# ScalarE's order of copies, interleaved Q products and a three-pass output projection in a cross-attention kernel

## The chip, the cores and the metric

The kernel runs on the 8 cores of one Trainium2 chip, one sequence of the batch on each core, with no exchange between them. The metric is the device time of the slowest core in microseconds. Before the change the median of three runs is 108.57 us (108.51 to 108.78).

## What is computed

One block of cross-attention and a feed-forward part, for each of 8 sequences of 256 tokens with 512 features, all in fp32 (16 heads of 32 features, inner width 2048):

```python
x = layer_norm(hidden_states, ln1_w, ln1_b)
q = x @ q_w + q_b;  k = ctx @ k_w + k_b;  v = ctx @ v_w + v_b      # per head
attn = softmax(where(mask, q @ k.T / sqrt(32), min))
hidden = (attn @ v) @ cproj_w + cproj_b + hidden_states
y = gelu(layer_norm(hidden, ln2_w, ln2_b) @ fc_w + fc_b)
return hidden + y @ proj_w + proj_b
```

## The kernel before

Each engine has one program written out by hand, and they meet in counting semaphores; the order of the work on an engine is the order of its calls. The context and most weights are used in a split form: a high part rounded to fp32r, and a low part, the fp32 value minus the high part. A product is then three fp32r passes (high by high, high by low, low by high; `three_passes`, L671 to L673, and L855 to L857 in the second matrix of the feed-forward part). ScalarE makes the high parts, VectorE or GpSimd the low ones. A product of unsplit fp32 operands is one call, for example the output projection c at L806.

The attention is done in 8 units (`UNITS`): two tiles t of 128 query tokens, and four groups g of four heads. For each unit u:

- TensorE `scores(u)` (L745): four heads side by side into banks 0 to 3, in three passes.
- VectorE `scores_out(u)` (L505): scale, mask and the row's negated maximum, from PSUM into `probs`.
- ScalarE `exps(u)` (L351): four exponentials with their sums.
- TensorE `transpose_probs(u)` (L771), eight transposes in two pairs of heads. ScalarE copies the first pair out (`copy_probs_t`, L358), VectorE the second (L512).
- VectorE `invert_sums(u)` (L517, L519): reciprocals, and a copy that spreads them over 128 columns. TensorE `spread_inverse(u)` (L757) transposes it, ScalarE `copy_inverse(u)` (L365) takes it out.
- TensorE `probs_values(u)` (L792), VectorE `scale_attention(u)` (L525), TensorE `project_c` (L806), which adds four units up in bank 7. VectorE `hidden(t)` (L530) adds the residual, and the statistics of the second normalisation follow (`y_stats`, `layer_moments`, L484 to L492, and `norm_y_out`, L495).

TensorE's loop holds, for u = 1 to 6: scores u+1, values u-1, transposes u, c of u-2, inverses u. Before the loop it does scores 0 and 1, the transposes of unit 0, V (`project_v`, L723 to L725) and then Q2 and Q3, the Q products of groups 2 and 3 (`project_q`, three passes, into banks 6 and 7). ScalarE's loop holds four exponentials of u+1, the copy of probs of u, the copy of the inverses of u, and in two rounds the high part of a weight tile (`tile_high`, L385). VectorE's loop holds two scores of u+1, the scaling of u-1, the other two scores, the copy of probs of u, and the reciprocals of u+1.

GpSimd makes low parts of weights (`tile_low`, L308), and ahead of them adds the bias of c to the residual (L317). The sync engine issues all loads. The feed-forward weights are 32 tiles of 256 KB (`STREAM`); the first 17 (`OWN`) have places of their own, the next ten take the places of the attention's weights once these are used (the queue waits for K, Q and V), and the last five those of the first tiles.

Of the kernel before, what the change touches and what calls it, by code (L numbers as in the profile page):

```python
# [17 lines left out]
fp32 = mybir.dt.float32  # L18
# [6 lines left out]
P = 128  # L25
# [11 lines left out]
FT = INNER // P  # L37
UNITS = QT * G
SCALE = float(np.float32(1.0 / np.sqrt(np.float32(HD))))
EPS = 1e-5  # L40
# [21 lines left out]

OWN = 17


def build(nc, x, ctx_t, mask, cols_in, rows_in, wq, wk, wv, wc, fc, proj, out):
    es = ExitStack()
    with es:
# [21 lines left out]
        y_hi, y_lo = [sb(n, [P, KT, LQ], fp32r, o) for n, o in zip(("y_hi", "y_lo"), xy)]  # L90
        ctx_sb = sb("ctx_sb", [P, KT, LK], fp32)
        ctx_hi, ctx_lo = [sb(n, [P, KT, LK], fp32r) for n in ("ctx_hi", "ctx_lo")]
        q_hi, q_lo, k_hi, k_lo = [sb(n, [P, G, LQ], fp32r) for n in ("q_hi", "q_lo", "k_hi", "k_lo")]
# [3 lines left out]
        inv_wide = sb("inv_wide", [P, 2, GH, HD], fp32)  # L97
        att = sb("att", [P, QT, G, P], fp32)
        h_hi, h_lo = [sb(n, [P, 4, LQ], fp32r) for n in ("h_hi", "h_lo")]
# [37 lines left out]
        wv_hi = sb("wv_hi", [P, KT, D], fp32r, w_at[3])  # L137
        wc_sb = sb("wc_sb", [P, KT, D], fp32)
        places = [(at(TILE), at(TILE)) for _ in range(OWN)]
        for here in w_at:  # L140
# [22 lines left out]
        K_BANK = (4, 5, 6, 7)  # L163
        Q_BANK = (4, 5, 6, 7)
        V_BANK = 7
# [10 lines left out]
            scores_mm scores_taken probs_made sums_inverted inv_spread inv_tr inv_copied probs_tr probs_t_act probs_t_dve  # L176
            pv_mm att_made c_mm cb_added hidden_made
            ln2_stats ln2_mv ln2_var ln2_rstd y_normed y_tr y_aff_act y_aff_dve y_split_hi y_split_lo
# [101 lines left out]
        def _(pool):  # L280
# [35 lines left out]
            for t in range(QT):  # L316
                pool.tensor_tensor(res[:, t, :], res[:, t, :], c_bias, ALU.add).then_inc(s["cb_added"], 1)  # L317
            tile_low(EARLY)
            tile_low(EARLY + 1)
# [18 lines left out]
        def _(act):  # L338
# [16 lines left out]
            def copy_probs_t(u, pair):  # L355
                act.wait_ge(s["probs_tr"], u * 2 + pair + 1)
                need(act, "pv_mm", u - 1)
                act.activation(probs_t[:, u % 2, 2 * pair:2 * pair + 2],  # L358
                               psum[:, PT_BANKS[pair], :].rearrange("p (h c q) -> p h c q", h=2, c=KC),
                               ACT.Copy).then_inc(s["probs_t_act"], 1)  # L360

            def copy_inverse(u):
# [80 lines left out]
            copy_probs_t(0, 0)  # L443
            copy_inverse(0)
            q_high(2)
            q_high(3)
            for u in range(1, UNITS - 1):
                exps(u + 1, range(GH))
                copy_probs_t(u, 0)
                copy_inverse(u)  # L450
                if 2 <= u < 4:
                    tile_high(EARLY + u - 2)
# [22 lines left out]
        def _(dve):  # L475
# [45 lines left out]
            def scale_attention(u):  # L521
                t, g = unit(u)
                dve.wait_ge(s["pv_mm"], u + 1)
                dve.wait_ge(s["inv_copied"], u + 1)
                dve.tensor_tensor(att[:, t, g, :], psum[:, PV_BANKS[u], 0:P], inv_t[:, u % 2, :], ALU.mult).then_inc(s["att_made"], 1)  # L525

# [90 lines left out]
            copy_values(1)  # L617
            q_low(2)
            q_low(3)
            for u in range(1, UNITS - 1):  # L620
                scores_out(u + 1, range(2))
                scale_attention(u - 1)
                scores_out(u + 1, range(2, GH))
                if u == UNITS - 2:
                    y_stats(0)
                    layer_moments(0, "ln2")
                copy_probs_t(u)
                invert_sums(u + 1)
                if u == UNITS - 3:
                    hidden(0)  # L630
            norm_y_out(0)
            copy_probs_t(UNITS - 1)
# [34 lines left out]
        def _(pe):  # L667
# [23 lines left out]
            def project_q(g):  # L691

                if g < 3:
                    pe.wait_ge(s["k_split_lo"], g + 1)
                else:
                    pe.wait_ge(s["v_copied"], KC)
                if Q_BANK[g] == PV_BANK:
                    pe.wait_ge(s["inv_copied"], 1)
# [30 lines left out]
            def scores(u):  # L729
# [20 lines left out]
            def spread_inverse(u):  # L750

                pe.wait_ge(s["inv_spread"], u + 1)
                if u < UNITS - 1:
                    need(pe, "att_made", u)
# [20 lines left out]
            def probs_values(u):  # L775

                t, g = unit(u)
                if u == 0:
                    pe.wait_ge(s["v_copied"], KC)
                    pe.wait_ge(s["q_split_lo"], G - 1)  # L780

                if u < UNITS - 1:
                    need(pe, "att_made", u)
                    pe.wait_ge(s["inv_copied"], u + 1)
                else:
# [10 lines left out]
            def project_c(t, groups):  # L796


                if t == 0:
                    pe.wait_ge(s["q_split_lo"], G)  # L800
# [3 lines left out]
                pe.wait_ge(s["att_made"], t * G + groups[-1] + 1)  # L804
# [109 lines left out]
            transpose_probs(UNITS - 1)  # L914
# [74 lines left out]
```

## Time and profile before

| What | Value |
|---|---|
| Median of three runs | 108.57 us |
| The profiled execution's own time | 108.52 us |
| Its span (slowest core, first to last instruction) | 106.7 us |
| TensorE busy | 99.4 us (93%) |
| ScalarE busy | 67.2 us (63%) |
| VectorE busy | 61.5 us (58%) |
| GpSimd busy | 42.2 us (40%) |
| Spans of the eight cores | 105.3 to 106.7 us |

The shares are averages over a stage of projections (to 28 us), a stage of attention (to 57 us) and the feed-forward part. Times in the views count from the first instruction of the slowest core. A timeline row has its start, the time that it was busy, the engine and the line. Where instructions follow closely on one engine, the distance between two starts is shorter than the busy time of one, since they overlap; sums are therefore made from starts.

### The profile page before, as it was taken

The page shows a single profiled execution, that of the slowest core. Times are in us where ns is not written, and L with a number is a line of the kernel's source. Part 1 is how long each engine was busy: PE and PEld are TensorE (multiplying, and loading weights), DVE is VectorE, ACT ScalarE, POOL GpSimd, SP SyncE. Part 2 cuts the span into 40 slices and gives each one's busy share as a digit, 9 for nine tenths or more (in the row PEclk, how much of TensorE's full clock was granted, in tenths as well). Part 3 has the DMA queues.
Part 4 walks back from the last instruction along what each step waited for, and adds up shares of the span by engine and source line. Part 5 has one row for each costly group of instructions (what it writes and reads, how often), then busy time and mean ns, then how long its engine had stood idle before and what let it go on. Part 6 is the DMA issues. An engine that isn't in the chain of part 4 may idle for free.

```text
span 106.7 us, 2255 instructions; the slowest of 8 cores (105.3 to 106.7 us)
## 1 busy us (share of the span) xinstructions
PE 99.4 (93%) x791; PEld 82.7 (77%) x791; DVE 61.5 (58%) x178; ACT 67.2 (63%) x179; POOL 42.2 (40%) x40
## 2 busy tenths in 40 slices
PE   6997899999997799999999999999999999999970
PEld 6985877768985665666658899899999999999860
DVE  0215874579438887789857788884564444111450
ACT  5220489877338899886796799996666666333300
POOL 3000519995440031300205139999996444100000
PEclk9999999999999999999999999999999999999999
DMA  3989999999999999830000009710000000000023
GB/s 82 169 223 330 284 328 260 270 355 366 355 290 295 277 315 323 271 120 31 0 6 0 3 28 169 260 41 0 0 0 0 9 0 0 0 0 0 0 81 116
DMA packets 7932, 15.10 MB, mean 141 GB/s; under 512 B 1010, under 2 KB 1266, under 8 KB 7794
## 3 DMA queue, kind: packets, MB, share of 16 engines
q1 hardware_dynamic: 7922, 14.97, 46.5%
q8 instruction: 6, 0.10, 0.4%
q14 instruction: 4, 0.03, 0.1%
HBM read 14.44 MB, written 0.52 MB: 140 GB/s over the span
## 4 chain that ended last, share of the span: by engine, by line
PE 65%; DMA 11%; ACT 9%; SPq 8%; issue 2%; DVE 1%; ACTq 0%; DVEq 0%
DMA wq_sb<-wq 11%; PE psum L673 7%; PE psum L672 7%; PE psum L671 7%; PE psum L855 7%; PE psum L856 7%; PE psum L857 6%; ACT probs L351 6%; PE psum L806 5%; PE psum L837 5%; PE psum L771 5%; PE psum L792 3%; SPq L237 2%; PE psum L745 2%; SPq L231 2%
## 5 line engine op out<-in xcount | busy, mean ns | idle before, releaser
L308 POOL TENSOR_TENSOR w_proj_lo<-w_proj_raw,w_proj_hi 128x512 fp32r<-128x512 f32 x15 | 21.6, 1454 | 20.4 <-ACT w_proj_hi L385 20.4
L351 ACT ACTIVATE probs<-probs,negmax 128x256 f32<-128x256 f32 x32 | 15.9, 498 | 4.1 <-DVE negmax L505 4.1
L546 DVE TENSOR_TENSOR h_lo<-psum,h_hi 128x256 fp32r<-128x256 f32 (+1 forms) x19 | 7.3, 382 | 17.5 <-ACT psum L395 17.2
L394 ACT ACTIVATE h_hi<-psum,cols 128x256 fp32r<-128x256 f32 (+1 forms) x19 | 8.5, 446 | 13.9 <-PE psum L673 12.6
L673 PE MATMUL psum<-y_hi,w_fc_lo 128*128 128x256 f32 x52 | 14.7, 283 | 0.0
L672 PE MATMUL psum<-y_lo,w_fc_hi 128*128 128x256 f32 x52 | 14.7, 283 | 0.0
L671 PE MATMUL psum<-y_hi,w_fc_hi 128*128 128x256 f32 x52 | 14.6, 282 | 0.0
L505 DVE CUSTOM_DVE_ANT_0 probs<-psum,mask_row 128x256 f32<-128x256 f32 x32 | 12.0, 418 | 1.6 <-PE psum L745 1.6
L553 DVE TENSOR_TENSOR w_fc_lo<-w_fc_raw,w_fc_hi 128x512 fp32r<-128x512 f32 x12 | 11.6, 967 | 1.8 <-ACT w_fc_hi L385 0.8
L855 PE MATMUL psum<-w_proj_hi,h_hi 128*128 128x512 f32 x30 | 12.1, 403 | 0.0
L856 PE MATMUL psum<-w_proj_lo,h_hi 128*128 128x512 f32 x30 | 11.8, 394 | 0.0
L857 PE MATMUL psum<-w_proj_hi,h_lo 128*128 128x512 f32 x30 | 11.7, 390 | 0.0
L671 PEld LDWEIGHTS psum<-y_hi,w_fc_hi 128*128 128x128 f32 x52 | 9.9, 190 | 0.6
L672 PEld LDWEIGHTS psum<-y_lo,w_fc_hi 128*128 128x128 f32 x52 | 9.9, 190 | 0.5
L385 ACT ACTIVATE w_proj_hi<-w_proj_raw 128x512 fp32r<-128x512 f32 x16 | 10.1, 637 | 0.0
L673 PEld LDWEIGHTS psum<-y_hi,w_fc_lo 128*128 128x128 f32 x52 | 9.9, 191 | 0.0
L771 PE MATMUL psum<-ident,probs 128*128 128x128 f32 x64 | 8.7, 279 | 0.0
L687 PE MATMUL psum<-ctx_sb,wk_sb 128*128 128x256 f32 x32 | 7.8, 386 | 0.8 <-DMA wk_sb<-wk 0.8
L771 PEld LDWEIGHTS psum<-ident,probs 128*128 128x128 f32 x64 | 6.8, 140 | 2.0 <-issue 1.2
L385 ACT ACTIVATE w_fc_hi<-w_fc_raw 128x512 fp32r<-128x512 f32 x13 | 8.2, 640 | 0.0
L806 PE MATMUL psum<-wc_sb,att 128*128 128x512 f32 x16 | 8.0, 598 | 0.1
L395 ACT ACTIVATE psum<-psum,cols 128x256 f32<-128x256 f32 (+1 forms) x19 | 7.9, 415 | 0.0
(101 smaller groups left out, 201.7 us busy)
## 6 DMA issues: line engine op xcount, KB each, us to landing
w_fc_raw<-fc SPq DMA_DIRECT2D x16, 256.0 KB, 12.7
w_proj_raw<-proj SPq DMA_DIRECT2D x16, 256.0 KB, 12.6
wk_sb<-wk SPq DMA_DIRECT2D x4, 256.0 KB, 5.8
wq_sb<-wq SPq DMA_DIRECT2D x4, 256.0 KB, 10.1
wv_sb<-wv SPq DMA_DIRECT2D x4, 256.0 KB, 8.3
wc_sb<-wc SPq DMA_DIRECT2D x1, 1024.0 KB, 14.8
ctx_sb<-ctx_t SPq DMA_DIRECT2D x2, 256.0 KB, 4.1
res<-x SPq DMA_DIRECT2D x2, 256.0 KB, 6.9
```

The lines of the kernel that those rows point to most:

```text
L308: pool.tensor_tensor(lo[:], raw[:], hi[:].bitcast(fp32), ALU.subtract).then_inc(s["tile_low_pool"], 1)
L351: act.activation(probs[:, u % 2, hh, :], probs[:, u % 2, hh, :], ACT.Exp, bias=negmax[:, u % 2, hh:hh + 1], scale=-1.0, accum_out=sums[:, ...
L385: act.activation(hi[:], raw[:], ACT.Copy).then_inc(s["tile_split_hi"], 1)
L505: dve.tensor_tensor_reduce(out=probs[:, u % 2, hh, :], in0=psum[:, hh, 0:LK], in1=mask_row[:, :], scale=-SCALE, scalar=LARGE, op0=ALU.add, ...
L671: nc.tensor.matmul(bank, a_hi, b_hi, start=(n == 0), stop=False)
L672: nc.tensor.matmul(bank, a_hi, b_lo, start=False, stop=False)
L673: ins = nc.tensor.matmul(bank, a_lo, b_hi, start=False, stop=(n == len(parts) - 1))
L771: ins = nc.tensor.transpose(psum[:, PT_BANKS[pair], col:col + P], probs[:, u % 2, 2 * pair + n, c * P:(c + 1) * P], ident[:, :])
L806: ins = nc.tensor.matmul(psum[:, C_BANK, :], att[:, t, g], wc_sb[:, g], start=(g == 0), stop=(g == G - 1))
L855: nc.tensor.matmul(acc, h_hi[:, i % 4, tokens], hi[:, :], start=(i == 0), stop=False)
L856: nc.tensor.matmul(acc, h_hi[:, i % 4, tokens], lo[:, :], start=False, stop=False)
L857: ins = nc.tensor.matmul(acc, h_lo[:, i % 4, tokens], hi[:, :], start=False, stop=end)
```

## The change

TensorE: Q2 moves to bank 0 and Q3 to bank 4, and between them stand the transposes of unit 1, the values of unit 0 and the scores of unit 2. c of unit 0 is done ahead of scores 3. In the loop the transpose of the inverses stands ahead of c. c of units 1 to 4 (`SPLIT`) is done in three fp32r passes.

ScalarE: the copies of a unit's probs and inverses stand between the second and the third exponential of the next unit. It makes four high parts of wc (128x512 each), two ahead of Q2's copy and two behind it, and the high part of the attention output of units 1 to 4 (128x128 each). VectorE makes the low parts of the latter, and its reciprocals of unit u move from the end of round u-1 to between the two pairs of scores in round u. GpSimd makes the four low parts of wc behind the bias additions. `wc_hi` takes the space of the context's split parts, the attention's high parts that of the context; for `wc_lo`, three places fewer are there for weight tiles (`OWN` 14).

```diff
-OWN = 17
+OWN = 14
+SPLIT = range(1, 5)
-        Q_BANK = (4, 5, 6, 7)
+        Q_BANK = (4, 5, 0, 4)
@@ GpSimd, behind the bias additions
+            for k in range(KT):
+                pool.wait_ge(s["wc_split_hi"], k + 1)
+                pool.tensor_tensor(wc_lo[:, k], wc_sb[:, k], wc_hi[:, k].bitcast(fp32), ALU.subtract).then_inc(s["wc_split_lo"], 1)
@@ ScalarE
+            def attention_high(u):
+                act.wait_ge(s["att_made"], u + 1)
+                act.activation(att_hi[:, u - SPLIT[0], :], att[:, u, :], ACT.Copy).then_inc(s["att_split_hi"], 1)
             copy_inverse(0)
+            copy_inverse(1)
+            act.wait_ge(s["wc_loaded"], 16)
+            act.wait_ge(s["v_mm"], KC)
+            wc_high(0)
+            wc_high(1)
             q_high(2)
+            copy_probs_t(1, 0)
+            wc_high(2)
+            wc_high(3)
+            exps(2, range(2))
             q_high(3)
-            for u in range(1, UNITS - 1):
-                exps(u + 1, range(GH))
+            exps(2, range(2, GH))
+            for u in range(2, UNITS - 1):
+                exps(u + 1, range(2))
                 copy_probs_t(u, 0)
                 copy_inverse(u)
+                if u - 1 in SPLIT:
+                    attention_high(u - 1)
+                exps(u + 1, range(2, GH))
                 if 2 <= u < 4:
                     tile_high(EARLY + u - 2)
@@ VectorE
+            def attention_low(u):
+                n = u - SPLIT[0]
+                dve.wait_ge(s["att_split_hi"], n + 1)
+                dve.tensor_tensor(att_lo[:, n, :], att[:, u, :], att_hi[:, n, :].bitcast(fp32), ALU.subtract).then_inc(s["att_split_lo"], 1)
             q_low(2)
+            copy_probs_t(1)
+            scores_out(2, range(2))
+            scale_attention(0)
+            scores_out(2, range(2, GH))
             q_low(3)
-            for u in range(1, UNITS - 1):
+            scale_attention(1)
+            invert_sums(2)
+            for u in range(2, UNITS - 1):
                 scores_out(u + 1, range(2))
-                scale_attention(u - 1)
+                if u > 2:
+                    scale_attention(u - 1)
+                    invert_sums(u)
                 scores_out(u + 1, range(2, GH))
                 if u == UNITS - 2:
                     y_stats(0)
                     layer_moments(0, "ln2")
                 copy_probs_t(u)
-                invert_sums(u + 1)
+                if u - 1 in SPLIT:
+                    attention_low(u - 1)
                 if u == UNITS - 3:
                     hidden(0)
+            invert_sums(UNITS - 1)
@@ TensorE
                 for g in groups:
-                    ins = nc.tensor.matmul(psum[:, C_BANK, :], att[:, t, g], wc_sb[:, g], start=(g == 0), stop=(g == G - 1))
+                    u = t * G + g
+                    if u in SPLIT:
+                        n = u - SPLIT[0]
+                        pe.wait_ge(s["wc_split_lo"], g + 1)
+                        pe.wait_ge(s["att_split_lo"], n + 1)
+                        nc.tensor.matmul(psum[:, C_BANK, :], att_hi[:, n], wc_hi[:, g], start=(g == 0), stop=False)
+                        nc.tensor.matmul(psum[:, C_BANK, :], att_hi[:, n], wc_lo[:, g], start=False, stop=False)
+                        ins = nc.tensor.matmul(psum[:, C_BANK, :], att_lo[:, n], wc_hi[:, g], start=False, stop=(g == G - 1))
+                    else:
+                        pe.wait_ge(s["att_made"], u + 1)
+                        ins = nc.tensor.matmul(psum[:, C_BANK, :], att[:, u], wc_sb[:, g], start=(g == 0), stop=(g == G - 1))
@@ scores(u): a bank that held a Q product
+                if Q_BANK[g] < GH:
+                    pe.wait_ge(s["q_split_lo"], g + 1)
@@ the order
             spread_inverse(0)
             project_v(1)
+            spread_inverse(1)
             project_q(2)
+            transpose_probs(1)
+            probs_values(0)
+            scores(2)
             project_q(3)
-            for u in range(1, UNITS - 1):
+            probs_values(1)
+            project_c(0, [0])
+            scores(3)
+            transpose_probs(2)
+            spread_inverse(2)
+            for u in range(3, UNITS - 1):
                 scores(u + 1)
                 probs_values(u - 1)
                 transpose_probs(u)
-                if u >= 2:
-                    project_c((u - 2) // G, [(u - 2) % G])
                 spread_inverse(u)
+                project_c((u - 2) // G, [(u - 2) % G])
```

## Rows read from the trace of the kernel before

**Rows 1.** The chain that ended last, shares of the span

```profile
PE 65%; DMA 11%; ACT 9%; SPq 8%; issue 2%; DVE 1%; ACTq 0%; DVEq 0%
```

**Rows 2.** Stage windows: length, PE, PEld, DVE, ACT, POOL busy, clock, DMA

```profile
44.50:47.70 3.20, 3.18 (x40) 2.08 (x39) 2.62 (x12) 2.52 (x10) 0.00 (x0) 1.00 0.41 147
...
65.00:103.00 38.00, 38.00 (x247) 34.63 (x246) 18.45 (x29) 22.43 (x50) 20.67 (x14) 1.00 0.11 28
```

**Rows 3.** Timeline of one round: start, us, engine, line; then VectorE, ScalarE

```profile
41.92 0.64 PE L792 MATMUL psum<-probs_t,values 128*32 128x128 f32 x16 [0.22 <-ACT inv_t L365]
42.50 1.09 PE L771 MATMUL psum<-ident,probs 128*128 128x128 f32 x8
43.42 1.02 PE L806 MATMUL psum<-wc_sb,att 128*128 128x512 f32 x2
44.29 0.27 PE L757 MATMUL psum<-ident,inv_wide 128*128 128x128 f32 x1
44.49 0.39 PE L745 MATMUL psum<-k_hi,q_hi 32*128 32x256 f32 x4
...
45.25 0.42 DVE L505 CUSTOM_DVE_ANT_0 probs<-psum,mask_row 128x256 f32<-128x256 f32 x1 [0.38 <-PE psum L745]
...
45.72 0.51 ACT L351 ACTIVATE probs<-probs,negmax 128x256 f32<-128x256 f32 x1 [0.68 <-DVE negmax L505]
```

**Rows 4.** Timeline, ScalarE: one round's copies; two weight tiles

```profile
39.11 0.51 ACT L351 ACTIVATE probs<-probs,negmax 128x256 f32<-128x256 f32 x1 [0.17 <-DVE negmax L505]
...
41.09 0.57 ACT L358 ACTIVATE probs_t<-psum 128x512 f32<-128x512 f32 x1
...
41.57 0.26 ACT L365 ACTIVATE inv_t<-psum 128x128 f32<-128x128 f32 x1
41.73 0.62 ACT L385 ACTIVATE w_proj_hi<-w_proj_raw 128x512 fp32r<-128x512 f32 x1
...
61.77 1.13 ACT L385 ACTIVATE w_fc_hi<-w_fc_raw 128x512 fp32r<-128x512 f32 x2
```

**Rows 5.** Chain in order of time: start, us; three-pass products 128x512

```profile
60.48 0.23 PE psum L855
...
61.19 0.23 PE psum L855
```

**Rows 6.** Timeline of the stage's front: TensorE, GpSimd, ScalarE, VectorE

```profile
25.20 0.48 PE L723 MATMUL psum<-wv_hi,ctx_hi 128*128 128x512 f32 x1
...
28.06 0.28 PE L671 MATMUL psum<-x_hi,wq_hi 128*128 128x256 f32 x1
...
28.13 2.54 POOL L317 TENSOR_TENSOR res<-res,rows 128x512 f32<-128x512 f32 x2 [2.53 <-DMA rows<-rows]
...
29.69 0.47 ACT L345 ACTIVATE q_hi<-psum,cols 128x256 fp32r<-128x256 f32 x1 [2.13 <-PE psum L673]
...
30.20 0.48 DVE L479 SCALAR_TENSOR_TENSOR q_lo<-psum,cols,q_hi 128x256 fp32r<-128x256 f32 x1 [1.25 <-ACT q_hi L345]
```

**Rows 7.** Timeline: a VectorE copy during a GpSimd subtraction

```profile
20.58 2.53 POOL L299 TENSOR_TENSOR x_lo<-x_aff,x_hi 128x512 fp32r<-128x512 f32 x2
...
22.08 1.11 DVE L519 COPY inv_wide<-inv_sum 128x128 f32<-128x128 f32 x1
```

**Rows 8.** Timeline of the tail: VectorE, then TensorE

```profile
48.18 0.68 DVE L530 TENSOR_TENSOR res<-psum,res 128x512 f32<-128x512 f32 x1
...
48.78 0.41 DVE L505 CUSTOM_DVE_ANT_0 probs<-psum,mask_row 128x256 f32<-128x256 f32 x1
...
51.98 0.17 DVE L517 RECIPROCAL inv_sum<-sums 128x4 f32<-128x4 f32 x1
...
52.32 0.54 DVE L495 TENSOR_SCALAR normed<-res,mv,rstd 128x512 f32<-128x512 f32 x1
...
54.72 1.95 PE L806 MATMUL psum<-wc_sb,att 128*128 128x512 f32 x4
```

**Rows 9.** Timeline, ScalarE: the split of a late weight tile

```profile
80.17 0.63 ACT L385 ACTIVATE w_fc_hi<-w_fc_raw 128x512 fp32r<-128x512 f32 x1
```

More of the change, by code:

```diff
@@ L90, in build @@
         y_hi, y_lo = [sb(n, [P, KT, LQ], fp32r, o) for n, o in zip(("y_hi", "y_lo"), xy)]
-        ctx_sb = sb("ctx_sb", [P, KT, LK], fp32)
-        ctx_hi, ctx_lo = [sb(n, [P, KT, LK], fp32r) for n in ("ctx_hi", "ctx_lo")]
+        ctx_at = [at(KT * LK * 4) for _ in range(3)]
+        ctx_sb = sb("ctx_sb", [P, KT, LK], fp32, ctx_at[0])
+        ctx_hi, ctx_lo = [sb(n, [P, KT, LK], fp32r, o) for n, o in zip(("ctx_hi", "ctx_lo"), ctx_at[1:])]
         q_hi, q_lo, k_hi, k_lo = [sb(n, [P, G, LQ], fp32r) for n in ("q_hi", "q_lo", "k_hi", "k_lo")]
@@ L97, in build @@
         inv_wide = sb("inv_wide", [P, 2, GH, HD], fp32)
-        att = sb("att", [P, QT, G, P], fp32)
+        att = sb("att", [P, UNITS, P], fp32)
+        att_hi, att_lo = [sb(n, [P, len(SPLIT), P], fp32r, o) for n, o in (("att_hi", ctx_at[0]), ("att_lo", None))]
         h_hi, h_lo = [sb(n, [P, 4, LQ], fp32r) for n in ("h_hi", "h_lo")]
@@ L138, in build @@
         wc_sb = sb("wc_sb", [P, KT, D], fp32)
+        wc_hi, wc_lo = [sb(n, [P, KT, D], fp32r, o) for n, o in (("wc_hi", ctx_at[1]), ("wc_lo", None))]
         places = [(at(TILE), at(TILE)) for _ in range(OWN)]
@@ L176, in build @@
             scores_mm scores_taken probs_made sums_inverted inv_spread inv_tr inv_copied probs_tr probs_t_act probs_t_dve
-            pv_mm att_made c_mm cb_added hidden_made
+            pv_mm att_made att_split_hi att_split_lo wc_split_hi wc_split_lo c_mm cb_added hidden_made
             ln2_stats ln2_mv ln2_var ln2_rstd y_normed y_tr y_aff_act y_aff_dve y_split_hi y_split_lo
@@ L444, in _, with wc_high @@
             copy_inverse(0)
+            def wc_high(k):
+                act.activation(wc_hi[:, k], wc_sb[:, k], ACT.Copy).then_inc(s["wc_split_hi"], 1)
+            copy_inverse(1)
[3 more added lines that the diff above has]
+            wc_high(1)
             q_high(2)
+            copy_probs_t(1, 0)
+            wc_high(2)
+            wc_high(3)
+            exps(2, range(2))
             q_high(3)
-            for u in range(1, UNITS - 1):
-                exps(u + 1, range(GH))
+            exps(2, range(2, GH))
+            for u in range(2, UNITS - 1):
+                exps(u + 1, range(2))
                 copy_probs_t(u, 0)
                 copy_inverse(u)
+                if u - 1 in SPLIT:
+                    attention_high(u - 1)
+                exps(u + 1, range(2, GH))
                 if 2 <= u < 4:
@@ L521, in scale_attention @@
             def scale_attention(u):
-                t, g = unit(u)
                 dve.wait_ge(s["pv_mm"], u + 1)
                 dve.wait_ge(s["inv_copied"], u + 1)
-                dve.tensor_tensor(att[:, t, g, :], psum[:, PV_BANKS[u], 0:P], inv_t[:, u % 2, :], ALU.mult).then_inc(s["att_made"], 1)
+                dve.tensor_tensor(att[:, u, :], psum[:, PV_BANKS[u], 0:P], inv_t[:, u % 2, :], ALU.mult).then_inc(s["att_made"], 1)
+            def attention_low(u):
+                n = u - SPLIT[0]
+                dve.wait_ge(s["att_split_hi"], n + 1)
+                dve.tensor_tensor(att_lo[:, n, :], att[:, u, :], att_hi[:, n, :].bitcast(fp32), ALU.subtract).then_inc(s["att_split_lo"], 1)
             def hidden(t):
@@ L691, in project_q @@
             def project_q(g):
-                if g < 3:
+                if g < 2:
                     pe.wait_ge(s["k_split_lo"], g + 1)
-                else:
-                    pe.wait_ge(s["v_copied"], KC)
-                if Q_BANK[g] == PV_BANK:
-                    pe.wait_ge(s["inv_copied"], 1)
+                elif g == 2:
+                    pe.wait_ge(s["scores_taken"], 2 * GH)
+                else:
+                    pe.wait_ge(s["probs_t_act"], 2)
                 out_q = psum[:, Q_BANK[g], 0:LQ]
@@ L752, in spread_inverse @@
                 pe.wait_ge(s["inv_spread"], u + 1)
-                if u < UNITS - 1:
+                if u == 1:
+                    pe.wait_ge(s["inv_copied"], 1)
+                elif u < UNITS - 1:
                     need(pe, "att_made", u)
@@ L779, in probs_values @@
                     pe.wait_ge(s["v_copied"], KC)
-                    pe.wait_ge(s["q_split_lo"], G - 1)
                 if u < UNITS - 1:
                     need(pe, "att_made", u)
-                    pe.wait_ge(s["inv_copied"], u + 1)
+                    pe.wait_ge(s["inv_copied"], max(u + 1, 2))
                 else:
@@ L799, in project_c @@
                 if t == 0:
-                    pe.wait_ge(s["q_split_lo"], G)
+                    pe.wait_ge(s["v_copied"], KC)
                 else:
@@ L803, in project_c @@
                 pe.wait_ge(s["wc_loaded"], 16)
-                pe.wait_ge(s["att_made"], t * G + groups[-1] + 1)
                 for g in groups:
-                    ins = nc.tensor.matmul(psum[:, C_BANK, :], att[:, t, g], wc_sb[:, g], start=(g == 0), stop=(g == G - 1))
+                    u = t * G + g
[9 more added lines that the diff above has]
+                        ins = nc.tensor.matmul(psum[:, C_BANK, :], att[:, u], wc_sb[:, g], start=(g == 0), stop=(g == G - 1))
                 if groups[-1] == G - 1:
```

## The prediction

> **What bounds the kernel now.** I read the chain of work that ended last first. TensorE holds 65% of it and ScalarE 9% [rows 1]. In the stage table the feed-forward part, from 65 us on, has TensorE busy for 38.00 of 38.00 us at full clock [rows 2]. Nothing of that part is edited apart from the places of some weight tiles, so it can only be moved as a block. What is at stake lies between 25 and 57 us. There, one round (one unit of four heads) on TensorE is: probs times values at 41.92, transposes at 42.50, output projection c at 43.42, transpose of the inverses at 44.29, next scores at 44.49 [rows 3]. VectorE takes the scores 0.76 us after they start, and the first exponential follows 0.47 us later [rows 3]. ScalarE has four exponentials (39.11 to 41.09, 1.98 us), a copy of transposed probs (0.48) and a copy of the inverses (0.16) in a row, and only then may probs times values run [rows 4]. So TensorE and ScalarE hand over to each other once a round, and TensorE waited 0.22 us for that copy [rows 3].
>
> **The front of the stage.** The V product of the second half starts at 25.20, Q2 behind it at 28.06, so V takes 2.86 us [rows 6]. New order, by the spacing of the rows: inverses of unit 1 (0.20) to 28.26, Q2 (12 products, 1.43: its first one at 28.06, the copy of the result at 29.69 [rows 6]) to 29.69, transposes of unit 1 (0.92) to 30.61, values of unit 0 (0.58) to 31.20. Scores 2 now also wait for Q2's low part, because Q2 sits in a scores bank: high at 28.26 + 1.63 = 29.89, low 0.51 later, some 0.5 long [rows 6], 30.9, covered. Scores 2 (0.60) end at 31.80, Q3 at 33.24, values 1 at 33.82, c of unit 0 (still one fp32 pass, 0.87 [rows 3]) at 34.69, and scores 3 start there. VectorE takes them at 35.45 and ScalarE starts their exponentials at 35.92. The first two copies that make wc high lie in ScalarE's wait for Q2 (after 28.5, when V is done and the context's space is free), the other two end at 31.9, before the exponentials of unit 2 can start (31.20 + 1.23 = 32.4). At 0.52 each (second of the pair at 61.77, [rows 4]) the four cost nothing; without that cover they would cost 2.1 us.
>
> **wc low on GpSimd, four copies.** They queue behind the bias additions, which start at 28.13 and take 1.27 each [rows 6]; four more of 1.27 end at 35.73. The low parts of proj tiles queued behind them are wanted some 20 us later. What matters is VectorE's spread of the inverses of unit 2, due when that unit's exponentials end: 33.85 + 0.99 + 0.13, reciprocal, 35.17. The same copy took 1.11 us at 22.08, in the middle of GpSimd's second subtraction, which ended at 23.11 [rows 7]; the median one took 0.23. I take it that the copy will stand until 35.73 and end at 35.81, so that unit 3's scores are taken 0.36 late: exponentials of unit 3 at S = 36.28. The bounds are 0 (it slips past: S = 35.92) and 1.2 (a whole GpSimd instruction).
> The Trainium skill (SBUF — State Buffer, "Who interferes with whom") says that a VectorE copy in a two-port mode and a GpSimd instruction exclude each other for the whole instruction. By that rule the wait is 0.36; with a mere slowing the total would come out near 108.35. Row 22.08 agrees with the rule.
>
> **ScalarE in the loop.** For a unit in rounds 2 to 5 it now has: exponentials 1.98, copy 0.48, inverses 0.16, attention high (128x128). The last is not in the trace; nearest is the copy of the inverses, spacing 0.16, own length 0.26 [rows 4]. I take 0.21. Sum 2.83, and 3.35 with a weight tile in rounds 2 and 3. TensorE's round becomes 0.65 scores + 0.58 + 0.92 + 0.20 + c. For c, three fp32r passes of 128x512 start 0.71 apart as a set (60.48 to 61.19 [rows 5]) against 0.87 for fp32: 0.16 less, 0.64 over four units. TensorE's round is then 3.06, but each part of it waits for a different half of ScalarE's work, so that ScalarE no longer idles: the copies stand after two exponentials instead of four, and the values of a unit may start about 1 us earlier. I therefore let ScalarE pace: exponentials of unit 6 at S + 3.35 + 3.35 + 2.83 = S + 9.53. The PE gain of 0.64 is hidden under this; it is real only as slack, and without it (c at 0.87) TensorE would be about 0.1 per round late in the two rounds without a tile.
> In round 5 attention high of unit 4 starts at S + 9.53 + 0.99 + 0.48 + 0.16, its low part on VectorE 0.35 later (the lag of a ScalarE copy to its reader: inverses at 41.57, values at 41.92 [rows 3, 4]) for 0.21 (bounds 0.16 and 0.29), then the first residual sum (0.60: 48.18 to 48.78 [rows 8]), then VectorE takes the scores of unit 7. That is E = S + 12.32 = 48.60, against 48.78 in the kernel before [rows 8].
>
> **The tail.** Before, VectorE went from 48.78 through scores of unit 7, statistics, copies and the normalisation at 52.32 to the last c at 54.72 [rows 8]. All this is kept, except that the reciprocal and spread of unit 6 now stand between the two halves of the scores, ahead of the statistics; in the old order that pair stood a round earlier, ahead of the first residual sum, with VectorE waiting anyway. They cost 0.34 (51.98 to 52.32 for a pair, rounded to 0.35) [rows 8], fully on this path. What is late next is the normalised Y, then its transposes, then values 6 and 7. So the last c starts at 54.72 + (48.60 - 48.78) + 0.35 = 54.89, 0.17 later.
>
> **Edits that I cost at nothing.** 14 own tile places instead of 17: the sync queue now waits at the 15th, 17th and 19th tile, and for the fourth Q product that is 33.3 instead of about 31; these tiles are wanted deep in the feed-forward part. Three more of them are loaded late, eight in all, as soon as the first feed-forward pieces free their places, shortly after the split at 61.77 [rows 4], and the first of the eight is split at 80.17 [rows 9]. With that cover gone ScalarE would stand at the split, the gelus behind it, for as long as a load is late. Semaphore renames and the new shape of att change no instruction.
>
> **Sum.** The profiled run took 108.52 with a span of 106.7; the median is 108.57. 108.52 + 0.17 = 108.69, forecast 108.7. Own range 108.4 to 109.1 (S 0 to +0.4 more, attention high and low at 0.16 or 0.26, four times).
>
> **Rivals.** A measurement of this kernel tells about 0.3% (0.33 us) from no change.
> (a) The spread of unit 2 misses GpSimd's work: S = 35.92, the sum gives 108.52 - 0.36 + 0.17 = 108.3; with attention high at 0.16 it is 108.2. For it: only half a microsecond separates 35.17 and 35.73.
> (b) As (a), and the reciprocal moved in the tail is hidden as well: 108.52 - 0.69 = 107.8. For it: the Y transposes may wait for the inverses of unit 7 and not for the normalised rows. Against: the normalisation at 52.32 comes straight behind that pair on VectorE [rows 8].
> (c) Slower: VectorE closes a second ring. Attention low waits at the head of its queue for attention high, with the next unit's scores behind it, and ScalarE waits for these. By the rows attention low ends 2.19 into ScalarE's round and the exponentials could start at 2.66, against 2.83. VectorE's own work was 2.62 us in the round from 44.5 to 47.7 [rows 2], 2.83 with the low part, so it has no room either. From the point where attention low ends later than 2.36 us into the round it decides; at 0.15 beyond in four rounds it costs 0.6: 109.3.
> (d) The change does not do what it says: wc high waits for wc or V, Q2's copy is late and the exponentials of unit 2 with it, by one or two copies of 0.52: 109.2 at worst.
>
> **How the numbers follow.** Forecast 0.40 (0.06 of it beyond +0.33), (a) 0.22 (0.08 of it beyond -0.33), (b) 0.16, (c) 0.18 and (d) 0.04 (half of it beyond). Faster 0.08 + 0.16 = 0.24; slower 0.06 + 0.18 + 0.02 = 0.26; the rest, 0.50, within 0.3%. The range goes from (b) to just short of (c)'s worst, 107.8 to 109.4.
>
> **What would show it.** The spread copy of unit 2 as long as the rest of a GpSimd subtraction, exponentials of unit 3 near 36.3. ScalarE without a wait from there to unit 6. c as three products 0.71 long. The first residual sum near 48.0, the last c near 54.9, and everything after it shifted alone. Wrong: ScalarE waiting for negmax in rounds 3 to 5 (then c), or TensorE's spans in the tail not following VectorE's normalisation (then b).

## The result, and the profile after

The changed kernel takes 108.88 us (median of 20 runs) against 108.54 us for the kernel before (20 runs). The ratio of the two is 1.0037, 95% interval 1.0022 to 1.0052: 0.34 us between the medians and about 0.40 by the ratio. The interval lies wholly above 1, and the repeat e1 below gives 1.0049, so the change is slower, by little. Runs in which some cores had a lower clock and a longer span (among them two of these 20, two of e10 and one of e9) are left out of the ratios, spans and rests. The profiled execution took 108.51 us, with a span of 106.3.

The page of the changed kernel, its first line and the shares of the chain that ended last:

```profile
span 106.3 us, 2285 instructions; the slowest of 8 cores (105.5 to 106.3 us)
...
PE 73%; DMA 7%; ACT 6%; DVE 4%; issue 4%; SPq 2%; DVEq 0%; ACTq 0%
```

TensorE's share of the chain went from 65 to 73% [rows 1], and the span of this one execution is not longer than the 106.7 of before. To compare stages I use one distance, called **the way** from here on: from TensorE's transpose of unit 0's inverses, just ahead of the second half of V, to its first call of the last c. It leaves out when the first loads land, but not the late loads, as e1 will show. Before it was 29.54 us on the slowest core (from 25.18 to 54.72 [rows 8]; 29.51 to 29.56 on six others and 29.70 on one):

```profile
25.18 0.27 PE L757 MATMUL psum<-ident,inv_wide 128*128 128x128 f32 x1
```

After it is 29.58 on the slowest core and 29.48 to 29.53 on the seven others. So the attention stage, where all of the change but the tile places lies, came out even.

The front of the stage in the timeline of the changed kernel (start, us, engine, line; TensorE, then VectorE, ScalarE and GpSimd):

```profile
24.70 0.27 PE L804 MATMUL psum<-ident,inv_wide 128*128 128x128 f32 x1
...
27.62 0.33 PE L804 MATMUL psum<-ident,inv_wide 128*128 128x128 f32 x1
...
29.21 1.03 PE L818 MATMUL psum<-ident,probs 128*128 128x128 f32 x8
...
31.31 0.39 PE L714 MATMUL psum<-x_hi,wq_hi 128*128 128x256 f32 x1
...
32.93 0.64 PE L838 MATMUL psum<-probs_t,values 128*32 128x128 f32 x16
33.51 1.12 PE L861 MATMUL psum<-wc_sb,att 128*128 128x512 f32 x2
34.56 0.39 PE L790 MATMUL psum<-k_hi,q_hi 32*128 32x256 f32 x4
...
26.69 0.87 DVE L547 COPY inv_wide<-inv_sum 128x128 f32<-128x128 f32 x1
...
34.73 0.23 DVE L547 COPY inv_wide<-inv_sum 128x128 f32<-128x128 f32 x1
35.32 0.42 DVE L533 CUSTOM_DVE_ANT_0 probs<-psum,mask_row 128x256 f32<-128x256 f32 x1 [0.36 <-PE psum L790]
...
35.79 0.51 ACT L358 ACTIVATE probs<-probs,negmax 128x256 f32<-128x256 f32 x1 [1.30 <-DVE negmax L533]
...
26.19 2.53 POOL L321 TENSOR_TENSOR res<-res,rows 128x512 f32<-128x512 f32 x2 [0.91 <-DMA rows<-rows]
28.86 5.04 POOL L324 TENSOR_TENSOR wc_lo<-wc_sb,wc_hi 128x512 fp32r<-128x512 f32 x4
```

The transpose at 24.70 is where the way begins. Read downwards: the transposes of unit 1 at 29.21, Q3 at 31.31, values at 32.93, c of unit 0 at 33.51, scores 3 at 34.56, and their exponentials at 35.79. Measured from the start of the way that is 11.09, where my walk had 36.28 - 25.18 = 11.10 with a collision and 10.74 without. There was no collision at 34.73: the spread took 0.23, since GpSimd had finished wc's low parts at 33.90. Instead the walk was too short by 0.35: Q3 held TensorE for 1.62 us, not 1.44, and c of unit 0 with the way to the next scores 1.05, not 0.87. These rows also show what I had not looked for: the spread of unit 1, at 26.69, took 0.87 us, behind the bias additions of 26.19.

The end of the loop, ScalarE and then VectorE:

```profile
45.25 0.51 ACT L358 ACTIVATE probs<-probs,negmax 128x256 f32<-128x256 f32 x1
...
46.24 0.59 ACT L365 ACTIVATE probs_t<-psum 128x512 f32<-128x512 f32 x1
46.72 0.27 ACT L377 ACTIVATE inv_t<-psum 128x128 f32<-128x128 f32 x1
46.87 0.32 ACT L372 ACTIVATE att_hi<-att 128x128 fp32r<-128x128 f32 x1
47.07 0.52 ACT L358 ACTIVATE probs<-probs,negmax 128x256 f32<-128x256 f32 x1
...
48.49 0.51 ACT L358 ACTIVATE probs<-probs,negmax 128x256 f32<-128x256 f32 x1 [0.32 <-DVE negmax L533]
...
47.22 0.29 DVE L558 TENSOR_TENSOR att_lo<-att,att_hi 128x128 fp32r<-128x128 f32 x1
47.43 0.68 DVE L563 TENSOR_TENSOR res<-psum,res 128x512 f32<-128x512 f32 x1
48.03 0.41 DVE L533 CUSTOM_DVE_ANT_0 probs<-psum,mask_row 128x256 f32<-128x256 f32 x1
```

The two exponentials of unit 6 start at 45.25, the copies at 46.24 and 46.72, attention high at 46.87, the other two exponentials at 47.07. Between 35.79 and 48.05 no row of ScalarE shows a wait, as forecast; its first wait is the 0.32 us before 48.49. Attention low comes 0.35 after attention high, and the residual sum, 47.43 to 48.03, 0.21 later. From the start of the way, VectorE is free for unit 7's scores after 23.33; before it was 23.60 (48.78 - 25.18 [rows 8]).

c of unit 2 in three passes, and the scores behind it:

```profile
42.87 0.47 PE L856 MATMUL psum<-wc_hi,att_hi 128*128 128x512 f32 x1
43.18 0.39 PE L857 MATMUL psum<-wc_lo,att_hi 128*128 128x512 f32 x1
43.41 0.40 PE L858 MATMUL psum<-wc_hi,att_lo 128*128 128x512 f32 x1
43.73 0.39 PE L790 MATMUL psum<-k_hi,q_hi 32*128 32x256 f32 x4
```

From 42.87 to 43.73 it is 0.86 us, not the 0.71 of [rows 5]: the first pass takes 0.31, and 0.32 pass from the last one to the scores. The tail, VectorE and then TensorE:

```profile
48.92 0.17 DVE L545 RECIPROCAL inv_sum<-sums 128x4 f32<-128x4 f32 x1
...
49.26 0.42 DVE L533 CUSTOM_DVE_ANT_0 probs<-psum,mask_row 128x256 f32<-128x256 f32 x1
...
51.92 0.54 DVE L523 TENSOR_SCALAR normed<-res,mv,rstd 128x512 f32<-128x512 f32 x1
...
54.28 1.95 PE L861 MATMUL psum<-wc_sb,att 128*128 128x512 f32 x4
```

The reciprocal and spread of unit 6 stand between the two pairs of scores, from 48.92 to the next scores at 49.26. From 48.03 to the last c it takes 6.25 us, before 5.94 (48.78 to 54.72 [rows 8]): 0.31 more.

### The profile page after: what moved, and what is told of

The parts are those of the page before. It is cut to its first block, busy times and chain, and to the rows that moved or that the text cites. A ratio compares the mean times of both kernels' runs of the same rounds, so it can differ in the third digit from the quotient of the medians.

```text
span 106.3 us, 2285 instructions; the slowest of 8 cores (105.5 to 106.3 us)
## 1 busy us (share of the span) xinstructions
PE 100.5 (95%) x795; PEld 83.6 (79%) x795; DVE 62.3 (59%) x182; ACT 69.6 (65%) x187; POOL 47.2 (44%) x44
## 4 chain that ended last, share of the span: by engine, by line
PE 73%; DMA 7%; ACT 6%; DVE 4%; issue 4%; SPq 2%; DVEq 0%; ACTq 0%
PE psum L714 7%; PE psum L716 7%; PE psum L715 7%; DMA wk_sb<-wk 7%; PE psum L910 7%; PE psum L911 7%; PE psum L912 6%; PE psum L892 5%; ACT probs L358 4%; PE psum L861 4%; PE psum L730 4%; PE psum L748 3%; PE psum L818 3%; PE psum L790 3%; PE psum L838 2%
## 5 line engine op out<-in xcount | busy, mean ns | idle before, releaser
L730 PEld LDWEIGHTS psum<-ctx_sb,wk_sb 128*128 128x128 f32 x32 | 5.8, 192 | 1.5 <-DMA wk_sb<-wk 0.9
```

Source lines behind the costliest of these rows:

```text
L730: ins = nc.tensor.matmul(out_k, wk_sb[:, g, k, :], ctx_sb[:, k, :], start=(k == 0), stop=(k == KT - 1))
```

## The experiments

Each experiment has 6 to 12 runs, beside the kernel before on the same chip; the changed kernel's first row has the 20 runs of the result. "Way" is the median of the eight cores of one profiled execution, with their range. "Longest span" is the median over the runs of the longest of the eight cores' spans, "rest" is a run's time less that span (median): what passes outside the first and the last instruction.

| Kernel | Ratio to before (95%) | Way, us | Longest span | Rest |
|---|---|---|---|---|
| before (beside e1 to e4) | 1 | 29.54 (29.51 to 29.70) | 106.60 | 1.77 |
| changed kernel | 1.0037 (1.0022 to 1.0052) | 29.51 (29.48 to 29.58) | 106.65 | 2.17 |
| e1 changed kernel again | 1.0049 (1.0025 to 1.0073) | 29.65 (29.48 to 29.89) | 106.80 | 2.17 |
| e2 four semaphores | 1.0002 (0.9974 to 1.0030) | 29.52 (29.52 to 29.55) | 106.65 | 1.79 |
| e3 order only | 0.9943 (0.9913 to 0.9973) | 28.99 (28.96 to 29.05) | 106.05 | 1.79 |
| e4 tiles later | 1.0093 (1.0060 to 1.0126) | 30.15 (30.13 to 30.17) | 107.20 | 2.17 |
| e5 14 places | 1.0005 (0.9980 to 1.0029) | 29.54 (29.53 to 29.66) | 106.60 | 1.78 |
| e6 more instructions | 1.0033 (1.0009 to 1.0058) | 29.55 (29.53 to 29.59) | 106.75 | 2.07 |
| e7 bias later | 1.0028 (0.9994 to 1.0062) | 29.52 (29.49 to 29.54) | 106.40 | 2.17 |
| e8 order, bias later | 0.9952 (0.9925 to 0.9979) | 28.99 (28.95 to 29.04) | 106.00 | 1.79 |
| e9 splits only | 1.0296 (1.0261 to 1.0331) | 32.58 (32.45 to 33.28) | 110.00 | 2.16 |
| e10 16 for ScalarE | 0.9985 (0.9959 to 1.0011) | 29.58 (29.53 to 29.69) | 106.90 | 1.80 |
| e11 16 for TensorE | 1.0002 (0.9971 to 1.0033) | 29.53 (29.51 to 29.56) | 107.10 | 1.82 |
| e12 high on GpSimd | 1.0002 (0.9980 to 1.0024) | 29.53 (29.50 to 29.55) | 106.70 | 2.09 |

Beside e9 to e12 the kernel before itself had a longest span of 106.90 and a rest of 1.79.

**Where is the difference? e1 and e2.** e1 has no edit. e2:

```diff
-            pv_mm att_made c_mm cb_added hidden_made
+            pv_mm att_made att_split_hi att_split_lo wc_split_hi wc_split_lo c_mm cb_added hidden_made
```

> The changed kernel again, beside the kernel before on one chip. In the profiled executions the distance from the first product of the second half of V to the last call of c was 29.52 us before (54.72 - 25.20) and 29.55 after (54.28 - 24.73), so the stage is even, while the medians differ by 0.34. Theory A: the difference lies outside the span of the cores (time minus the longest span was 1.82 before and 2.21 after). Then the time is 0.2 to 0.5 above before, the stage again within 0.05 of 29.5 and the remainder again near 2.2. Theory B: it lies in the loads, which land at other times and lengthen the front in some executions. Then time minus span is the same for both and the longest span differs.

> The kernel before with four more semaphores that nothing uses. Theory A, in its first form (what lies outside the span grows with the semaphores of the program): 0.3 to 0.4 us slower than before with the same spans and the time minus the longest span near 2.2. If the semaphores have nothing to do with it: within 0.1 us of before, remainder near 1.8.

The rest is 2.17 again against 1.77: 0.4 us of the difference lie outside the span. It is not the semaphores (1.79). So theory A names the right place, outside the span, but its cause, the semaphores, is wrong. Theory B holds for 0.2 more: the longest span is 106.80 against 106.60, and the way is 29.80 to 29.89 on three of the eight cores. One of them, core 1 of e1 (VectorE, TensorE, GpSimd):

```profile
26.86 1.18 DVE L547 COPY inv_wide<-inv_sum 128x128 f32<-128x128 f32 x1
...
28.10 0.33 PE L804 MATMUL psum<-ident,inv_wide 128*128 128x128 f32 x1 [0.21 <-DVE inv_wide L547]
...
26.67 2.53 POOL L321 TENSOR_TENSOR res<-res,rows 128x512 f32<-128x512 f32 x2 [1.20 <-DMA rows<-rows]
```

VectorE's spread of unit 1 starts 0.19 us into the first bias addition and stands for 1.18 us. In the new order TensorE transposes it right behind V, at 28.10 instead of about 27.75, and Q2 and all the rest follow. The additions start when a late load lands, and that differs from core to core and run to run. In the kernel before, the same stand cost nothing. VectorE on core 0, where the additions start at 26.43 and the way is 29.53:

```profile
26.60 1.20 DVE L519 COPY inv_wide<-inv_sum 128x128 f32<-128x128 f32 x1
```

On core 5 of e1 the load landed late, at 27.83, and the collision that the prediction described came about: wc's low parts run to 35.32 and the spread of unit 2 falls into the last of them (VectorE, then GpSimd):

```profile
34.52 0.89 DVE L547 COPY inv_wide<-inv_sum 128x128 f32<-128x128 f32 x1
...
30.31 5.01 POOL L324 TENSOR_TENSOR wc_lo<-wc_sb,wc_hi 128x512 fp32r<-128x512 f32 x4
```

Its way is 29.73.

**One half alone: e3.** The new order without the splits; the copies, low parts, tiles and semaphores of the splits go with them:

```diff
-SPLIT = range(1, 5)
+SPLIT = range(0)
-OWN = 14
+OWN = 17
-            act.wait_ge(s["v_mm"], KC)
-            wc_high(0)
-            wc_high(1)
...
```

> The new order on TensorE, ScalarE and VectorE alone: c stays one fp32 call in every unit, no split of wc or of the attention output, 17 own tile places and no new semaphore. ScalarE paces the loop: its rounds lose attention high (0.15 to 0.2 each, three of them before unit 6), so the first residual sum comes 0.5 earlier than in the changed kernel, unless TensorE's round (0.16 longer with fp32 c, 3.22) paces in the rounds without a tile; I expect the last c 0.2 to 0.4 nearer to V than 29.5. If instead the fp32r passes carry the change, the distance grows to 29.8 or more. Theory A: remainder back at 1.8, so 108.2 against 108.5 of before.

The way is 28.99, 0.55 shorter than before, more than the 0.2 to 0.4 expected, and the time 0.57% below before. The order alone beats the kernel before, and by the two ratios the changed kernel too. The residual sum starts 22.07 after the start of the way, 0.59 earlier than in the changed kernel (22.66). c of unit 2 on core 3 of e3, in fp32, and the scores behind it:

```profile
42.43 1.03 PE L850 MATMUL psum<-wc_sb,att 128*128 128x512 f32 x2
43.39 0.39 PE L779 MATMUL psum<-k_hi,q_hi 32*128 32x256 f32 x4
```

0.96 us against 0.86 in three passes. In place, the three passes save 0.10 a unit, not the 0.16 of the forecast.

**The other half alone: e9.** The old order, with the four copies of wc in ScalarE's waits, attention high behind the copy of the inverses and attention low behind VectorE's copy of probs:

```diff
                 copy_inverse(u)
+                if u - 1 in SPLIT:
+                    attention_high(u - 1)
                 if 2 <= u < 4:
@@ VectorE
                 copy_probs_t(u)
+                if u - 1 in SPLIT:
+                    attention_low(u - 1)
                 invert_sums(u + 1)
```

> The other half of the change alone: the old order on every engine, with wc and the attention output of units 1 to 4 split and c of these units in three passes. The order alone took 0.54 off the way to the last c and the whole change 0.02, so if the two halves add up, this one comes to 30.05 (0.5 longer than 29.54), and with 0.4 more outside the span to 109.2. If the splits only cost in the new order, where ScalarE's copies stand between its exponentials, the way is 29.4 to 29.6 here (TensorE saves 0.16 a unit) and the time 108.7.

Neither: the way is 32.45 at least, 2.91 longer. On its slowest core, VectorE and then ScalarE (where a row has [..], the idle time before it and what ended it):

```profile
37.62 0.68 DVE L534 COPY probs_t<-psum 128x512 f32<-128x512 f32 x1
39.45 0.29 DVE L551 TENSOR_TENSOR att_lo<-att,att_hi 128x128 fp32r<-128x128 f32 x1 [1.15 <-ACT att_hi L371]
...
39.12 0.30 ACT L371 ACTIVATE att_hi<-att 128x128 fp32r<-128x128 f32 x1
...
40.47 0.51 ACT L358 ACTIVATE probs<-probs,negmax 128x256 f32<-128x256 f32 x1 [0.53 <-DVE negmax L527]
```

and the waits of VectorE for attention high (us in total, times, longest):

```profile
DVE att_lo L551 <- ACT att_hi L371: 4.6, 4, 1.1
```

Attention high comes after four exponentials and two copies, VectorE waits 1.15 us for it at the head of its queue, the next unit's scores stand behind it, and ScalarE waits 0.53 for these at 40.47. That is the second ring of rival (c), closed: each step of a round waits for the one before it, and the last one holds up the next round. The halves do not add up (-0.55 and +2.91 against -0.03). In the new order attention high comes after two exponentials and VectorE waits 0.5 us for it instead of 1.15; that this is what makes the splits bearable is likely but not tested by itself. e9 is also only one way to place the splits in the old order. Attention low stands ahead of the reciprocals of the next unit there, and no other place was tried.

**Does ScalarE pace? e4 and e12.** e4 moves the two weight tiles behind the loop:

```diff
-                if 2 <= u < 4:
-                    tile_high(EARLY + u - 2)
+            tile_high(EARLY)
             copy_probs_t(UNITS - 1, 0)
             copy_inverse(UNITS - 1)
             affine_y(0)
+            tile_high(EARLY + 1)
@@ GpSimd
-            tile_low(EARLY)
-            tile_low(EARLY + 1)
             ln2_rstd(0)
+            tile_low(EARLY)
+            tile_low(EARLY + 1)
             tile_low(READY - 1)
```

> The changed kernel with the two weight tiles that ScalarE splits in rounds 2 and 3 moved behind the loop, and their low parts on GpSimd behind the first reciprocal root. If ScalarE paces the loop (two rounds of 3.35, two of 2.80), the two rounds shrink to TensorE's or VectorE's 3.06 at least: 0.5 to 0.6 off in front of the first residual sum, and the last c 0.5 nearer to V (29.0). If TensorE or VectorE paces, nothing moves (29.5).

The residual sum starts 22.34 after the start of the way, 0.32 earlier than the 22.66 of the changed kernel, for 1.04 us less work on ScalarE. So ScalarE paced here, with little room to the next pace: scores 5, 6 and 7 start 3.22 and 3.21 apart, instead of 3.33 twice. But the way grew to 30.15. VectorE and GpSimd in its tail:

```profile
51.68 1.50 DVE L523 TENSOR_SCALAR normed<-res,mv,rstd 128x512 f32<-128x512 f32 x1
...
51.55 1.34 POOL L312 TENSOR_TENSOR w_proj_lo<-w_proj_raw,w_proj_hi 128x512 fp32r<-128x512 f32 x1
```

The normalisation, 0.54 us before [rows 8], starts 0.13 into GpSimd's subtraction, which ends at 52.89, and ends itself at 53.18: 1.50 us, 0.96 more. With the 0.32 gained ahead of it this makes the way 0.64 longer, as measured.

e12 takes e7 (below) and lets GpSimd make attention high:

```diff
-                if u - 1 in SPLIT:
-                    attention_high(u - 1)
@@ GpSimd
+            def attention_high(u):
+                pool.wait_ge(s["att_made"], u + 1)
+                pool.tensor_copy(att_hi[:, u - SPLIT[0], :], att[:, u, :]).then_inc(s["att_split_hi"], 1)
+            attention_high(1)
+            attention_high(2)
             tile_low(EARLY)
+            attention_high(3)
             tile_low(EARLY + 1)
+            attention_high(4)
```

> The changed kernel with the bias additions later, and the high parts of the attention output made by GpSimd, which idles in the loop, instead of ScalarE. If ScalarE's four copies are what the splits cost in the loop (the first residual sum at 22.66 after the first transposed inverses, 22.07 in the order alone), it comes back to 22.1 or below and the last c to 29.0. If the fp32r passes or VectorE's low parts cost it, it stays at 22.6 and 29.5. A cost of its own is possible where a GpSimd copy stands in the way of VectorE's spread: then single cores are late by up to 0.4.

It stays at 29.54. Its slowest core, TensorE, then VectorE and GpSimd:

```profile
41.90 0.39 PE L797 MATMUL psum<-k_hi,q_hi 32*128 32x256 f32 x4
...
44.14 0.33 PE L811 MATMUL psum<-ident,inv_wide 128*128 128x128 f32 x1
44.35 0.47 PE L863 MATMUL psum<-wc_hi,att_hi 128*128 128x512 f32 x1
...
45.21 0.39 PE L797 MATMUL psum<-k_hi,q_hi 32*128 32x256 f32 x4
...
39.15 0.29 DVE L565 TENSOR_TENSOR att_lo<-att,att_hi 128x128 fp32r<-128x128 f32 x1 [0.43 <-POOL att_hi L328]
...
42.67 0.42 DVE L540 CUSTOM_DVE_ANT_0 probs<-psum,mask_row 128x256 f32<-128x256 f32 x1 [0.42 <-PE psum L797]
...
43.77 0.31 DVE L554 COPY inv_wide<-inv_sum 128x128 f32<-128x128 f32 x1
...
36.37 2.51 POOL L325 TENSOR_TENSOR res<-res,rows 128x512 f32<-128x512 f32 x2 [1.17 <-DVE inv_wide L554]
38.82 0.30 POOL L328 CAST att_hi<-att 128x128 fp32r<-128x128 f32 x1
```

Two things hide the gain. Attention high of unit 1 comes behind the late bias additions, and VectorE waited 0.43 us for it at 39.15. And another ring closes at the same length: scores at 41.90, taken by VectorE at 42.67, spread at 43.77, transposed at 44.14, c at 44.35, next scores at 45.21, a round of 3.31. With the transpose of the inverses moved ahead of c, c lies in that ring. So ScalarE's copies are not shown to be the cost by themselves: when they go, TensorE and VectorE pace at 3.31, and e3 on core 3 has 3.27 (40.12 to 43.39).

Where the splits cost their time can be read from starts, counted from the start of the way:

| | Scores 5 | Scores 6 | Scores 7 | Residual sum |
|---|---|---|---|---|
| e3, core 3 (no splits) | 15.42 | 18.69 | 21.97 | 22.08 |
| e7, core 5 (changed kernel, bias later) | 15.64 | 18.97 | 22.30 | 22.66 |
| e12, core 0 (high parts on GpSimd) | 15.78 | 19.09 | 22.40 | 22.68 |

Of the 0.58 between e3 and e7, 0.22 is there by scores 5. In that round VectorE waits 0.37 us for attention high of unit 1 (0.43 in e12), and e4, whose ScalarE has one weight tile less to split by then, has scores 5 at 15.64 too. The next two rounds add 0.11. The last 0.25 arises between scores 7 and the residual sum, where attention low of unit 4 stands in front of it on VectorE (e7, core 5):

```profile
47.31 0.29 DVE L559 TENSOR_TENSOR att_lo<-att,att_hi 128x128 fp32r<-128x128 f32 x1
47.52 0.68 DVE L564 TENSOR_TENSOR res<-psum,res 128x512 f32<-128x512 f32 x1
```

So most of the cost, 0.47, lies at the two places where VectorE does or awaits a part of the split, and moving attention high to GpSimd leaves both. No run takes attention low off VectorE, so this is a reading of the traces and not a test.

**The shared port: e7 and e8.** wc's low parts first, and:

```diff
+            pool.wait_ge(s["inv_spread"], 3)
             pool.wait_ge(s["rows_loaded"], 16)
```

> The changed kernel with GpSimd's two jobs in the other order: the four low parts of wc first, which depend on no late load, and the bias additions only when VectorE has spread the inverses of unit 2. In the second look at the changed kernel, three cores had the spread of unit 1 stand for 1.06 to 1.18 us behind a bias addition and came to the last c 0.26 to 0.35 later than 29.54, and one had the spread of unit 2 stand for 0.89 and came 0.2 later. If the port that VectorE and GpSimd share is why the longest span is 0.2 longer than before, every core shows 29.50 and the longest span is back at 106.6: 108.8. If it is the loads themselves, nothing changes: 109.0.

> The new order alone (c in fp32 throughout, no splits, 17 places) with the bias additions behind the spread of unit 2. The order alone was 0.54 nearer to the last c than before and 0.6 us faster. Only one of its eight profiled cores lost 0.05 to the shared port, so I expect no more than 0.1 below it: 107.7. It would be slower only if the bias additions came too late for the first residual sum (22 us after the first transposed inverses), which they do not: they end near 13.

In e7 every core has a way of 29.49 to 29.54 and no spread of units 1 or 2 stands; the longest span is 106.40, 0.4 below e1's. So the scatter of e1 came from GpSimd's work standing in front of VectorE's spreads. The interval of the ratio still reaches to no difference from before and to that of the changed kernel. e8 gains nothing over e3.

**What is outside the span: e5, e6, e10, e11.** e5 changes `OWN` alone. e6 adds, where the engines idle:

```diff
+            for n in range(16):
+                act.activation(spare[:, n:n + 1], ident[:, 0:1], ACT.Copy)
@@ and 8 memsets each at the end of VectorE and GpSimd
-            warm(44)
+            warm(52)
```

e10 has the 16 activations alone, e11 the 8 warm-up products alone.

> The kernel before with 14 own tile places instead of 17 and nothing else. Time minus the longest span was 1.77 before, 2.17 with the change, 1.79 with four more semaphores and 1.79 with the new order alone. If those 0.4 us outside the span come with the tile places (eight late loads instead of five), the remainder here is 2.17 and the time 0.4 above before. If they come with the number of instructions, it is 1.77 and the time that of before.

> The kernel before with 16 one-column copies at the end of ScalarE's program, 8 one-column memsets at the end of VectorE's and of GpSimd's, and 8 more warm-up products at the start of TensorE's. All of them lie where the engine would idle. If the 0.4 us outside the span come with the number of instructions, the remainder is 2.1 or more and the time 0.4 above before; if they come with the tile places, 1.77 and no difference. The distance from the first transposed inverses to the last c stays 29.54.

> The kernel before with only the 16 one-column copies at the end of ScalarE's program. With additions on four engines the time minus the longest span rose from 1.78 to 2.07. If it goes by ScalarE's program, it is 2.0 or more here and 1.78 with the additions of TensorE alone; if it goes by the whole, both lie near 1.8 to 1.9.

> The kernel before with only the 8 more warm-up products (16 instructions with their weight loads) at the start of TensorE's program. If the time outside the span goes by TensorE's program, 2.0 or more here and 1.78 with ScalarE's additions. The span itself is to stay at 106.6, since TensorE waits for the first weights there.

The tile places do nothing (1.78). Instructions that compute nothing do: 2.07, between 1.77 and 2.18 in single runs, with an unchanged way. By the counts of the profile's first line, 2255, 2256 and 2271 instructions have a rest of 1.77 to 1.82 and 2284, 2285 and 2303 one of 2.07 to 2.17. ScalarE's program alone or TensorE's alone doesn't raise it. Nor does the count alone settle it: e12 has as many as the changed kernel (2285), but a rest of 1.79 to 2.46 in single runs against 2.11 to 2.21. Whether it goes by the whole or by the programs of VectorE or GpSimd, and what is done in these 0.4 us, stays open; it wasn't tried.

## Why the prediction was right, and where it was not

- **Forecast.** 108.7 in a range of 107.8 to 109.4; measured 108.88 against 108.54. The range held it, but the change came out 0.37% slower by the ratio, a little beyond the 0.3% that the prediction took for no change. The sum did not arrive there by the right path, and that is luck: it gave 0.17 inside the span, where the way shows -0.03 (+0.04 on the slowest core), and missed 0.4 outside it.
- **The front.** A step that failed is the spacing taken from other places: Q3 is 0.18 longer than the rows that I used, and c with the way to the scores is 0.18 longer. By this alone S, the start of unit 3's exponentials, was forecast 0.35 too early.
- **The collision of wc low with the spread of unit 2**, which the sum took at 0.36 and rival (a) at nothing: it didn't occur at 34.73. In e1 it did on single cores; one with a spread of 0.89 us had a way of 29.73, 0.2 over 29.51. A spread of 0.65 (the changed kernel's core 7) cost nothing, since VectorE has 0.36 to wait for TensorE behind it (the row at 35.32). The mechanism exists, but I took the landing of one load on one core for that of all, and with a front 0.35 too short I left no cover for it. The two errors cancelled to 0.01 at S, by luck. What GpSimd's work in front of VectorE really costs is the spread of unit 1, which the old order covers with V and Q2 and the new one doesn't: a queue that I did not walk past.
- **ScalarE paces the loop.** Right in the changed kernel: no wait from 35.79 to 48.05, S to the end of the residual sum 12.24 against 12.32. e4 confirms it, e12 shows the next ring right behind it. TensorE's own round was sized too short: 3.06 forecast, 3.21 to 3.22 in e4, where c takes 0.86 and not 0.71. By the prediction's own terms three TensorE rounds with an fp32 c (3.22) are 0.13 longer than its 9.53, in all and not in each round.
- **c in three passes.** Forecast 0.16 saved a unit, 0.10 measured (0.96 to 0.86). That the saving brings nothing on the path fits the runs: the kernel without it (e3) has the shorter way.
- **The tail.** 0.35 forecast, 0.31 measured. The pair of unit 6 is fully on the path; rival (b) falls.
- **Edits at nothing.** The tile places: right (e5). wc's high parts: right on the rows, 28.16 to 31.5, ahead of the exponentials.
- **Rivals.** (a) is what the profiled execution shows at unit 2, but for the front. (c) came in part in the new order: VectorE waits 0.37 to 0.52 us for attention high in three rounds, but ScalarE waits for no score in rounds 3 to 5. In the old order it came in full (e9). (d) didn't. Time outside the span was no rival, and is the largest term of the difference.

Shown are: the order alone -0.55 on the way, the splits +0.52 on top of it (28.99 to 29.51), and 0.4 outside the span, where kernels with added instructions have it too. The sum, 0.37, is close to the measured 0.34 to 0.40. Where the splits cost 0.52 is read from the starts of e3, e7 and e12; no edit tests it. What causes the 0.4 outside the span is open.

## What to carry to other kernels

Test the halves of a change alone: here one half gains 0.57%, the other, placed as in e9, costs 3% by itself, and the pair hides both. When a step is moved, look at the small copies on every queue that its new place makes urgent, above all VectorE copies that GpSimd can stand in front of. Compare spans and times separately: a difference that no core's span shows is not in the schedule.

## What the runs showed of the hardware

- A VectorE copy or normalisation from SBUF to SBUF that starts during a GpSimd subtraction or addition of 128x512 ends only after that has ended. The spread of 0.23 us took 1.18 in e1 (to 28.04; the first of the two additions, half of their 2.53 us, ends near 27.94) and up to 1.34 (e2, core 1); the normalisation took 1.50 instead of 0.54 in e4 (to 53.18, the subtraction to 52.89). The Trainium skill (SBUF — State Buffer, "Who interferes with whom") has this as an exclusive lock held for the whole instruction, and the rows agree.
- Time outside the cores' spans was 1.8 us in the kernels with 2255 to 2271 instructions and 2.1 or 2.2 us in those with 2284 to 2303, one of them with additions that compute nothing (e6). Which instructions count for it, no run shows.
- A set of three fp32r passes of 128x512 took 0.86 us between transposes and scores, and 0.71 among others of its kind [rows 5].
